# A linear-attention and mixture-of-experts block: the first tile's head and first two experts moved into the last attention slot

## The chip, the cores and the metric

The kernel runs on one core of one Trainium2 chip. The metric is the device time of one execution in microseconds (us), the median of several. The engines are named as in the profile: PE (matrix multiplications; PEld is its weight load, PEclk its granted clock as a share of full speed), DVE (elementwise work and reductions), ACT (activation functions and copies), POOL (elementwise work on SBUF) and SP (which issues the DMAs here). Each engine takes its own instructions in order; they meet at semaphores.

## The reference

Sixteen sequences of 512 rows with 128 features go through two halves, each with a residual and a layer norm:

```
x = layernorm(x + attention(x))      # per head: S = a_t * S + k_t v_t ; o_t = S q_t  (8 heads of 128)
h = x @ lin0 + b ; h = silu(h @ w1 + b1) * (h @ w2 + b2)
scores = softmax(h @ gate.T); top 4 of 8 experts, weights normalised to sum 1 (combine)
h = sum over experts combine[e] * (silu(h @ w1[e]) * (h @ w3[e])) @ w2[e]   + shared (two more blocks of 128)
h = h @ lin1 + b ; h = silu(h @ w1' + b1') * (h @ w2' + b2')
x = layernorm(x + h)
```

## The kernel before

**Attention.** It runs in 64 slots: 16 sequences (`b`), 4 pairs of heads each (`p`), `P = 4 b + p`. Slot P is a recurrence over block sizes: PE makes the scores of step j (`scores`), DVE scales q and k by products of gates (`grow`), PE makes the scores of step j+1 from them, up to j = 7. Between the scores, each engine's queue holds work of the neighbours: projections of slot P+1, and the state updates and outputs of slot P-1. In the last slot (P = 63) there is no next slot, so only the work of slot 62 stands between the scores. After it, PE drains slot 63: `transposes_of_k`, `state_updates`, `outputs` (lines 800 to 805), with ACT's `take_kT` and `first_states` (1083 to 1085) and DVE's `states` (1420) between them. `s_done` and `av_done` tell of states and of outputs. Then DVE does residual and layer norm of sequence 15 (`ln_halves`, `ln_variance`, `ln1_apply`, lines 1422 to 1424; POOL's `ln_rstd` between the last two).

**Feed-forward.** It runs in 16 tiles (n), one per sequence. The head of a tile is a chain across PE, ACT and DVE: `head_x` (four transposes, split into a high and a low part), `head_z` (six matmuls, Silu on ACT, product on DVE, which gives `xt32`), `head_xt` (high and low part of it), `head_gate` (eight matmuls), `logits`, `exp_logits`, `rank_experts`, `finish_ranks`, `choose` (which gives the expert weights `comb`), `weights_t` (four transposes on PE), `take_weights_t` (ACT copies them to `comb_t`). Then `spread_weights` on SP stores `comb_t` to DRAM and loads it back, spread over the partitions, in four DMAs into `cw` (`cw_in`).

A tile has ten experts (e): two shared, which need no weights, then eight routed. Per expert PE does `up` (three matmuls for g, three for u), ACT `silu_expert`, DVE `gate_expert` (a routed expert is first multiplied by its `cw`, line 1510, then by u, line 1517), ACT and POOL split the result (`high_gc`, `low_gc`), and three experts later PE does `down` (`LAG = 3`). Line 846 lets u of expert e wait for `gate_expert` of e-2. The head of tile n+1 and the tail of tile n-1 are spread over the experts of tile n: `head_x` after e = 0, `head_z` after 2, `head_gate` after 4, `choose` after 7, `weights_t` after 9.

**Around the change.** Tile 0 has no earlier tile. Its head runs by itself after attention: PE waits for the residual of sequence 15 (`res_done`, line 906, because the head writes the bank of the attention outputs), ACT for all outputs (line 1167), and DVE has its part behind the layer norm (1566 to 1572). `weights_t(0)` follows the up matmuls of e = 1 (line 892). The matmuls of three passes carry lines 539 to 541 wherever they are called.

Of the kernel before, what the change touches and what calls it, by code (L numbers as in the profile page):

```python
# [5 lines left out]
def gated_linear_attention_and_moe_block(  # L6
# [58 lines left out]
    C = 128  # L65
# [19 lines left out]
    with ctx:  # L85
# [112 lines left out]


# [139 lines left out]
        def _(sp):  # L339
# [121 lines left out]
        def _(pool):  # L461
# [39 lines left out]
            ln_rstd(B - 1)  # L501
# [21 lines left out]
        def _(pe):  # L523
# [166 lines left out]

            pe.wait_ge(ident_done, 2)
# [49 lines left out]
            def body(b, first=False, last=False):  # L741
                for p, P, has_prev, has_next in slots(b, first, last):
# [34 lines left out]
                    scores(par, P, 5)  # L777
                    if has_prev:
# [29 lines left out]
            def head_x(n):  # L808

                pe.wait_ge(nat_in, (n + 1) * 16)  # L810
                for c in range(NC):
                    mm = nc.tensor.transpose(h0_ps[:, c * C:(c + 1) * C], x_nat[:, c, :], ident[:, :])
                mm.then_inc(f_x1T, 1)

            def head_z(n):
                pe.wait_ge(a_x1T, n + 1)
                pe.wait_ge(v_x1T, n + 1)
                await_count(pe, v_h, n - 2)
                three_passes(h0_ps[:, :], lambda i: swf[i][:, 0:D], lambda i: x1T[i][:, :])
                three_passes(h1_ps[:, :], lambda i: swf[i][:, D:2 * D], lambda i: x1T[i][:, :]).then_inc(f_z, 1)  # L820

            def head_gate(n, par):

                pe.wait_ge(v_xt32, n + 1)
                await_count(pe, a_ct, n)
                for c in range(NC):
                    mm = nc.tensor.matmul(ct_ps[:, c * C:(c + 1) * C], xt32[:, c * C:(c + 1) * C], gate_t[:, :],
                                          start=True, stop=True)
                mm.then_inc(f_gate, 1)

            def weights_t(n):

                pe.wait_ge(v_comb, n + 1)
                for c in range(NC):
                    mm = nc.tensor.transpose(ct_ps[0:E, c * C:(c + 1) * C], comb[:, c, :], ident[:, :])
                mm.then_inc(f_ct, 1)

            def up(n, par, e):
                k = n * NE + e
                await_count(pe, a_sg, k - 1)  # L840
                if e == 0:
                    pe.wait_ge(a_xt, n + 1)
                    pe.wait_ge(v_xt, n + 1)
                three_passes(g_ps[e % 2][:, :], lambda i: ew1[i][:, expert(e) * FH:(expert(e) + 1) * FH],
                             lambda i: xt_sb[par][i][:, :]).then_inc(f_g, 1)
                await_count(pe, v_gu, k - 1)
                three_passes(u_ps[e % 2][:, :], lambda i: ew3[i][:, expert(e) * FH:(expert(e) + 1) * FH],
                             lambda i: xt_sb[par][i][:, :]).then_inc(f_u, 1)

            def down(n, par, e):  # L850

                pe.wait_ge(p_gc, n * NE + e + 1)
                if e == 0:
                    await_count(pe, a_r, n)
                    await_count(pe, v_r, n)
                three_passes(r_ps[:, :], lambda i: ew2[i][:, expert(e) * D:(expert(e) + 1) * D], lambda i: gc_part[i][(par * NE + e) % 4],
                             start=e == 0, stop=e == NE - 1).then_inc(f_down, 1)

            def tail_z(n):

                pe.wait_ge(a_r, n + 1)
                pe.wait_ge(v_r, n + 1)
                three_passes(h0_ps[:, :], lambda i: swf[i][:, 2 * D:3 * D], lambda i: r_sb[i][:, :])
                three_passes(h1_ps[:, :], lambda i: swf[i][:, 3 * D:4 * D], lambda i: r_sb[i][:, :]).then_inc(f_zo, 1)

            def tail_h(n):
                pe.wait_ge(v_h, n + 1)
                for c in range(NC):
# [741 lines left out]
```

## Time and profile before

| | us |
|---|---|
| median of 3 runs (range) | 1812.88 (1812.57 to 1818.45) |
| the profiled execution | 1823.8 |
| its span, first to last instruction | 1822.0 |
| attention, until the last output matmul | 1344.3 |
| from there to the first routed product of tile 0 | 23.3 |
| the 16 tiles from that product to the end | 454.4 |

Over the whole span PE is busy 93%, DVE 80%, ACT 59% and POOL 34%. The profiled execution is 0.6% longer than the median; differences are worked out on its time line and set against the median. In rows of busy time by stretch the columns are the stretch, its length, then busy us (and number of instructions) of PE, PEld, DVE, ACT and POOL, PEclk, the DMA engines' busy share and GB/s. In rows of a time line the columns are start, duration, engine, line, operation, output and inputs, shapes, count, and in brackets the idle time of the engine before it with what ended it.

### The profile page before, as it was taken

The numbers are of one execution on the slowest core, as the hardware profiler recorded it, in microseconds if no ns is written. First come the engines' busy times: TensorE is split into PE (matmuls) and PEld (weight loads), VectorE is DVE, ScalarE is ACT, GpSimd is POOL, SyncE is SP. The second block draws the span as 40 slices with busy tenths as digits, with TensorE's granted clock in tenths as the row PEclk, the third lists the DMA queues.
The fourth block names the chain that finished last, engine by engine and source line by source line (L and its number), as shares of the span: only waits on it lengthen the run. The fifth ranks groups of instructions, "written<-read, shape, count | busy, mean of one in ns | idle before, by whom it ended". The sixth has DMA issues, their size and how long they took to land.

```text
span 1822.0 us, 81575 instructions
## 1 busy us (share of the span) xinstructions
PE 1699.3 (93%) x35591; PEld 1401.9 (77%) x35591; DVE 1453.9 (80%) x3326; ACT 1074.1 (59%) x2352; POOL 610.8 (34%) x470
## 2 busy tenths in 40 slices
PE   6999999999999999999999999999978999999996
PEld 5888878878888788887887888878857777777775
DVE  4888788787878888787877887877857888888886
ACT  5666555655665556655665565655536666666663
POOL 3322232232322232232323222222204554555544
PEclk9999999999999999999999999999989999999998
DMA  7000000000000000000000000000002322223311
GB/s 215 4 9 10 3 10 3 10 4 10 4 9 10 3 9 4 9 4 9 3 10 9 4 9 4 9 4 9 4 14 98 116 82 94 105 71 117 103 67 64
DMA packets 38129, 60.80 MB, mean 33 GB/s; under 512 B 3080, under 2 KB 24848, under 8 KB 37776
## 3 DMA queue, kind: packets, MB, share of 16 engines
q1 hardware_dynamic: 37776, 55.59, 9.1%
q8 instruction: 283, 4.64, 1.1%
q14 instruction: 70, 0.57, 0.1%
HBM read 46.93 MB, written 4.46 MB: 28 GB/s over the span
## 4 chain that ended last, share of the span: by engine, by line
PE 68%; DVE 14%; issue 8%; ACT 5%; DMA 3%; DVEq 0%; POOL 0%; SPq 0%; ACTq 0%; POOLq 0%
PE bank L539 8%; PE bank L672 8%; PE bank L627 7%; PE bank L541 7%; PE bank L540 7%; PE bank L682 5%; PE bank L658 5%; PE bank L630 5%; PE bank L579 5%; PE bank L589 4%; PE bank L646 3%; DVE kt_sb L1510 3%; PE bank L615 3%; DVE v_sb L1517 3%; DMA ew_raw<-cw_dram 2%
## 5 line engine op out<-in xcount | busy, mean ns | idle before, releaser
L471 POOL TENSOR_TENSOR rn_sb<-ss_sb,expo 128x8 f32<-128x8 f32 x128 | 213.5, 1668 | 785.1 <-DVE ss_sb L1272 785.1
L1227 DVE TENSOR_TENSOR qq_sb<-qq_sb,tot_sb 128x512 f32<-128x512 f32 (+1 forms) x384 | 264.5, 689 | 188.1 <-PE bank L627 149.5
L1227 DVE TENSOR_TENSOR k_sb<-k_sb,tot_sb 128x512 f32<-128x512 f32 (+1 forms) x384 | 321.9, 838 | 5.3 <-PE bank L630 5.1
L997 ACT ACTIVATE at_sb<-diag_sb 32x256 f32<-32x256 f32 x256 | 106.0, 414 | 170.6 <-DVE diag_sb L1239 165.9
L972 ACT ACTIVATE v_sb<-bank,rn_sb 128x128 f32<-128x128 f32 x512 | 139.7, 384 | 83.0 <-PE bank L541 80.1
L627 PEld LDWEIGHTS bank<-qq_sb,k_sb 128*32 128x32 f32 x12288 | 128.7, 110 | 58.4 <-issue 43.6
L627 PE MATMUL bank<-qq_sb,k_sb 128*32 128x16 f32 x12288 | 149.8, 185 | 22.3 <-issue 20.5
L961 ACT ACTIVATE a_sb<-bank 128x512 f32<-128x512 f32 x128 | 76.5, 598 | 154.2 <-PE bank L541 145.6
L672 PE MATMUL bank<-v_sb,at_sb 128*128 128x128 f32 x1024 | 151.5, 291 | 5.0 <-issue 2.5
L539 PE MATMUL bank<-wg_hi,ew_hi 128*128 128x512 f32 x320 | 135.2, 423 | 20.1 <-DVE v_sb L1517 20.1
L507 POOL TENSOR_TENSOR wq_lo<-v_sb,wq_hi 128x512 fp32r<-128x512 f32 x80 | 111.9, 1403 | 114.4 <-ACT wq_hi L1120 114.4
L507 POOL TENSOR_TENSOR wk_lo<-v_sb,wk_hi 128x512 fp32r<-128x512 f32 x80 | 113.2, 1419 | 105.7 <-ACT wk_hi L1120 105.7
L314 POOL TENSOR_TENSOR tot_sb<-a_sb 128x512 f32<-128x512 f32 x64 | 89.8, 1403 | 160.3 <-ACT a_sb L961 125.0
L672 PEld LDWEIGHTS bank<-v_sb,at_sb 128*128 128x128 f32 x1024 | 127.1, 194 | 10.3 <-issue 5.8
L630 PE MATMUL bank<-qq_sb,k_sb 128*32 128x32 f32 (+1 forms) x3072 | 121.9, 208 | 8.5 <-issue 7.8
L630 PEld LDWEIGHTS bank<-qq_sb,k_sb 128*32 128x32 f32 (+1 forms) x3072 | 104.9, 122 | 30.3 <-issue 15.8
L540 PE MATMUL bank<-wg_lo,ew_hi 128*128 128x512 f32 x320 | 125.9, 393 | 0.0
L541 PE MATMUL bank<-wg_hi,ew_lo 128*128 128x512 f32 x320 | 125.8, 393 | 0.0
L579 PEld LDWEIGHTS bank<-ones_wide,sq_sb 128*32 128x32 f32 x8192 | 83.0, 111 | 52.9 <-issue 43.6
L1113 ACT ACTIVATE sq_sb<-bank 128x512 f32<-128x512 f32 x160 | 94.5, 591 | 44.5 <-PE bank L541 44.0
L682 PE MATMUL bank<-s_sb,qq_sb 128*128 128x128 f32 x768 | 113.5, 284 | 2.8 <-DVE s_sb L1265 2.2
L579 PE MATMUL bank<-ones_wide,sq_sb 128*32 128x1 f32 x8192 | 96.0, 172 | 19.8 <-issue 18.2
(191 smaller groups left out, 4291.0 us busy)
## 6 DMA issues: line engine op xcount, KB each, us to landing
ew_raw<-cw_dram SPq DMA_DIRECT2D x32, 768.0 KB, 6.4
x_nat<-in_L_attn_x_dram SPq DMA_DIRECT2D x16, 256.0 KB, 3.1
x_nat<-x_all SPq DMA_DIRECT2D x16, 256.0 KB, 2.5
ew_raw<-cw_dram SPq DMA_DIRECT2D x16, 256.0 KB, 3.7
e_sb<-cw_dram SPq DMA_DIRECT2D x16, 256.0 KB, 7.1
out_dram<-k_sb SPq DMA_DIRECT2D x16, 256.0 KB, 2.3
ew_raw<-in_L_ffn_exp_w_dram SPq DMA_DIRECT2D x3, 512.0 KB, 5.1
qq_sb<-in_L_attn_Wq_dram SPq DMA_DIRECT2D x1, 512.0 KB, 3.7
```

What stands on the lines that cost most here:

```text
L471: nc.gpsimd.tensor_tensor(rn_sb[par][:, i, :, :].rearrange("p h c -> p (h c)"), ss_sb[:, i * G:(i + 1) * G], expo[:, 0:G], ALU.pow).then_i ...
L507: nc.gpsimd.tensor_tensor(gc_part[1][(par * NE + e) % 4], gc[(par * NE + e) % 4], gc_part[0][(par * NE + e) % 4].bitcast(fp32), ALU.subtra ...
L539: nc.tensor.matmul(out_ap, stat(0), mov(0), start=start, stop=False)
L540: nc.tensor.matmul(out_ap, stat(0), mov(1), start=False, stop=False)
L541: return nc.tensor.matmul(out_ap, stat(1), mov(0), start=False, stop=stop)
L579: mm = nc.tensor.matmul((nb_ps, su_ps)[i][n * SB:(n + 1) * SB, col:col + 1], sq_sb[:, i * HP + h, lo:lo + SB], ones_wide[:, 0:1], start=Tr ...
L627: mm = nc.tensor.matmul(out[n * SB:(n + 1) * SB, g * HB:(g + 1) * HB], k_sb[par][:, left:left + SB], halves(qd_sb[par][:, left:left + SB], ...
L630: mm = nc.tensor.matmul(out[2 * m * n:2 * m * n + m, g * m:(g + 1) * m], k_sb[par][:, left:left + m], qd_sb[par][:, left + m:left + 2 * m] ...
L672: nc.tensor.matmul(y_ps[:, c * D:(c + 1) * D], at_sb[par][:, h * NC + c, :], v_sb[par][:, c, h * D:(h + 1) * D], start=p == 0 and h == 0 a ...
L682: mm = nc.tensor.matmul(y_ps[:, c * D:(c + 1) * D], qd_sb[par][:, lo:lo + C], s_sb[:, h, c - 1, :], start=False, stop=p == NP - 1 and h == ...
L972: last = nc.scalar.activation(v_sb[par][:, c, h * D:(h + 1) * D], pj[n][:, at:at + D], ACT.Copy, scale=rn_sb[par][:, 1, h, c:c + 1])
L1227: return nc.vector.tensor_tensor(view, view, by, ALU.mult)
```

## The change

Nothing is computed in another way; instructions move to other places of the five queues.

- The head of tile 0 stands in the last attention slot, between its scores, on PE, ACT and DVE. It uses banks 0, 1 and 5 in place of 4, 5 and 6 (`head_banks`), and `q_sb[0]` for `xt32` (`xt32_of`); none of these has a user left in that slot.
- The g matmuls of expert 0 stand there too; the g of expert 1, and u of both, stand among the transposes and state updates of the drain, followed by `weights_t(0)`, all ahead of the last outputs. On ACT `silu_expert(0, 0)` stands ahead of `first_states`, `silu_expert(0, 1)` and `take_weights_t(0)` behind it. On DVE the rest of the choice stands ahead of `states`, and the two `gate_expert` behind it, ahead of the layer norm of sequence 15.
- `ffn` of tile 0 begins at e = 2, and the steps of tile 1's head move there to later experts (`at_x` and so on).
- `ln1_apply` of sequence 15 moves to the end of tile 0, its `ln_rstd` behind `low_gc` of e = 1, and `load_x1` waits for its own sequence in place of all 16.

```diff
+        def head_banks(n):
+            return (banks[0], banks[1], banks[5]) if n == 0 else (h0_ps, h1_ps, ct_ps)
+        def xt32_of(n):
+            return q_sb[0][:, 0:T] if n == 0 else xt32
 # SP
                 if n > 0:
                     sp.wait_ge(f_x1T, n)
-                if n == 1:
-                    sp.wait_ge(x1_done, B)
+                    sp.wait_ge(x1_done, n + 1)
 # POOL
-            ln_rstd(B - 1)
...
                         low_gc(b + par, par, e)
+                        if e == 1 and first and par == 0:
+                            ln_rstd(B - 1)
 # PE
+                    end = last and p == NP - 1
                     if has_prev:
                         transposes_of_k(1 - par, P - 1, 0)
+                    if end:
+                        head_x(0)
...
                     scores(par, P, 4)
+                    if end:
+                        head_z(0)
                     if has_prev:
                         outputs_of_chunk(prev_p, P - 1, b if p else b - 1, 0)
...
                     scores(par, P, 5)
+                    if end:
+                        head_gate(0, 0)
                     if has_prev:
                         outputs_of_state(prev_p, P - 1, 0)
...
+                    if end:
+                        pe.wait_ge(e_lo, 3)
+                        up_gate(0, 0, 0)
                     scores(par, P, 7)
...
-            for h in range(HP):
-                transposes_of_k(P % 2, P, h, last=True)
+            transposes_of_k(P % 2, P, 0, last=True)
+            up_gate(0, 0, 1)
+            transposes_of_k(P % 2, P, 1, last=True)
             for h in range(HP):
                 state_updates(P % 2, P, h)
+                up_linear(0, 0, h)
+            weights_t(0)
             for h in range(HP):
                 outputs(NP - 1, P, B - 1, h)
...
+                    at_x, at_z, at_gate = (2, 3, 5) if n == 0 else (0, 2, 4)
                     for e in range(NE):
-                        up(n, par, e)
+                        if n > 0 or e >= 2:
+                            up(n, par, e)
...
-            pe.wait_ge(res_done, B)
-            head_x(0)
-            head_z(0)
-            head_gate(0, 0)
 # ACT
                     if has_prev and p == NP - 1:
                         take_kT(P - 1, 0)
+                    if end:
+                        head_x(0)
...
+                    if end:
+                        act.wait_ge(fold_bias, 1)
+                        head_z(0)
+                        head_xt(0, 0)
                     spread_diagonal(par, P)
                     take_scores_32(par, P)
+                    if end:
+                        exp_logits(0)
...
                 take_kT(B * NP - 1, h)
+            silu_expert(0, 0)
             first_states(B * NP - 1)
+            silu_expert(0, 1)
+            take_weights_t(0)
...
+                    at_x, at_z, at_xt, at_exp = (2, 3, 4, 6) if n == 0 else (0, 2, 3, 5)
...
-            act.wait_ge(av_done, B * NP * HP)
-            act.wait_ge(fold_bias, 1)
-            head_x(0)
-            head_z(0)
-            head_xt(0, 0)
-            exp_logits(0)
 # DVE
+                        if last and p == NP - 1:
+                            if j == 3:
+                                head_x(0)
+                            if j == 4:
+                                head_z(0)
+                            if j == 5:
+                                head_xt(0, 0)
+                            if j == 6:
+                                logits(0)
...
             P = B * NP - 1
+            rank_experts(0)
+            finish_ranks(0)
+            choose(0)
             states(P % 2, P)
+            for e in range(2):
+                gate_expert(0, 0, e)
             dve.wait_ge(av_done, B * NP * HP)
             ln_halves(B - 1, y3, x_rows(B - 1))
             ln_variance(B - 1)
-            ln1_apply(B - 1)
...
+                    at_x, at_z, at_xt, at_lg, at_rank, at_ranked, at_choice = range(2, 9) if n == 0 else (0, 2, 3, 4, 5, 6, 7)
...
+                        if e == 9 and n == 0:
+                            ln1_apply(B - 1)
...
-            head_x(0)
-            head_z(0)
-            head_xt(0, 0)
-            logits(0)
-            rank_experts(0)
-            finish_ranks(0)
-            choose(0)
```

## Rows read from the trace of the kernel before

**Rows 1.** Busy us (x instructions) of each engine in five stretches, and PEclk.

```profile
1318.00:1348.00 30.00, 21.21 (x440) 18.35 (x438) 16.91 (x49) 10.35 (x26) 1.01 (x1) 1.00 0.01 2
1321.90:1344.40 22.50, 17.30 (x396) 15.15 (x396) 11.86 (x32) 5.85 (x15) 0.00 (x0) 1.00 0.01 2
1344.40:1367.60 23.20, 15.80 (x62) 12.10 (x62) 10.44 (x33) 11.19 (x16) 3.60 (x3) 0.78 0.12 44
1348.20:1358.40 10.20, 7.00 (x20) 5.44 (x21) 4.52 (x13) 4.11 (x5) 0.00 (x0) 0.50 0.07 27
1446.90:1475.00 28.10, 26.96 (x125) 20.89 (x124) 24.28 (x51) 17.61 (x31) 15.36 (x12) 1.00 0.26 95
```

**Rows 2.** The chain of waits, 1344 to 1368: start, us, what.

```profile
1344.37 0.70 DVE res L1279
...
1346.70 0.17 DVE ve L1298
...
1347.98 1.11 DVE x_all L1303 x4
...
1349.84 0.77 PE bank L539
...
1361.32 0.58 ACT comb_t L1125
```

**Rows 3.** Time lines of DVE and PE at the first routed product.

```profile
1367.62 0.69 DVE L1510 TENSOR_TENSOR kt_sb<-sq_sb,ew_raw 128x512 f32<-128x512 f32 x1 [5.68 <-DMA ew_raw<-cw_dram]
...
1369.16 0.80 PE L539 MATMUL bank<-wg_hi,ew_hi 128*128 128x512 f32 x1 [2.60 <-DVE v_sb L1517]
```

**Rows 4.** Time line of PE, last slot and drain.

```profile
1323.71 0.55 PE L646 MATMUL bank<-ident,k_sb 128*128 128x128 f32 x3 [0.58 <-ACT kt_sb L979]
...
1337.98 0.55 PE L646 MATMUL bank<-ident,k_sb 128*128 128x128 f32 x3 [0.58 <-ACT kt_sb L979]
1338.36 1.68 PE L658 MATMUL bank<-v_sb,kt_sb 128*128 128x128 f32 x12
...
1341.83 0.94 PE L682 MATMUL bank<-s_sb,qq_sb 128*128 128x128 f32 x6 [0.90 <-DVE s_sb L1265]
```

**Rows 5.** Time line of PE in tile 0, at full clock.

```profile
1360.41 0.60 PE L835 MATMUL bank<-ident,comb 128*8 128x128 f32 x4
...
1362.24 0.39 PE L539 MATMUL bank<-xT_hi,swf_hi 128*128 128x512 f32 x1
...
1363.63 0.40 PE L539 MATMUL bank<-wg_hi,ew_hi 128*128 128x512 f32 x1
...
1371.88 1.14 PE L827 MATMUL bank<-gate_t,k_sb 128*128 128x128 f32 x8
```

**Rows 6.** Time line of DVE, last slot and tile 0.

```profile
1329.75 1.12 DVE L1265 SCALAR_TENSOR_TENSOR s_sb<-s_sb,tot_sb,bank 128x128 f32<-128x128 f32 x4
...
1369.02 0.75 DVE L1436 SCALAR_TENSOR_TENSOR k_sb<-bank,swf_b,qq_sb 128x512 f32<-128x512 f32 x1
...
1371.97 1.75 DVE L1510 TENSOR_TENSOR kt_sb<-sq_sb,ew_raw 128x512 f32<-128x512 f32 x1
...
1383.54 0.18 DVE L1488 SCALAR_TENSOR_TENSOR picked<-rank,ex 128x32 f32<-128x32 f32 x1
...
1384.19 0.19 DVE L1496 TENSOR_TENSOR comb<-picked,rden 128x32 f32<-128x32 f32 x1
...
1392.47 1.65 DVE L1510 TENSOR_TENSOR kt_sb<-sq_sb,ew_raw 128x512 f32<-128x512 f32 x1 [2.03 <-DMA ew_raw<-cw_dram]
```

**Rows 7.** Time line of ACT, drain of slot 63 and tile 0.

```profile
1340.08 0.45 ACT L987 ACTIVATE s_sb<-bank 128x128 f32<-128x128 f32 x2 [1.02 <-PE bank L658]
...
1357.12 1.28 ACT L1113 ACT_TABLE_LOAD   x1
1358.41 0.60 ACT L1113 ACTIVATE sq_sb<-bank 128x512 f32<-128x512 f32 x1
...
1386.38 0.57 ACT L1125 ACTIVATE comb_t<-bank 8x512 f32<-8x512 f32 x1
```

More of the change, by code:

```diff
@@ L688, in outputs, with head_x, head_z @@
                 outputs_of_state(p, P, h)
+            def head_x(n):
+                pe.wait_ge(nat_in, (n + 1) * 16)
+                if n == 0:
+                    pe.wait_ge(pj_evac, B * NP * 8)
+                for c in range(NC):
+                    mm = nc.tensor.transpose(head_banks(n)[0][:, c * C:(c + 1) * C], x_nat[:, c, :], ident[:, :])
+                mm.then_inc(f_x1T, 1)
+            def head_z(n):
+                pe.wait_ge(a_x1T, n + 1)
+                pe.wait_ge(v_x1T, n + 1)
+                await_count(pe, v_h, n - 2)
+                if n == 1:
+                    pe.wait_ge(a_ct, 1)
+                three_passes(head_banks(n)[0][:, :], lambda i: swf[i][:, 0:D], lambda i: x1T[i][:, :])
+                three_passes(head_banks(n)[1][:, :], lambda i: swf[i][:, D:2 * D], lambda i: x1T[i][:, :]).then_inc(f_z, 1)
@@ new lines, in head_gate, with weights_t @@
+            def head_gate(n, par):
+                pe.wait_ge(v_xt32, n + 1)
+                await_count(pe, a_ct, n)
+                for c in range(NC):
+                    mm = nc.tensor.matmul(head_banks(n)[2][:, c * C:(c + 1) * C], xt32_of(n)[:, c * C:(c + 1) * C], gate_t[:, :],
+                                          start=True, stop=True)
+                mm.then_inc(f_gate, 1)
+            def weights_t(n):
+                pe.wait_ge(v_comb, n + 1)
+                for c in range(NC):
+                    mm = nc.tensor.transpose(head_banks(n)[2][0:E, c * C:(c + 1) * C], comb[:, c, :], ident[:, :])
+                mm.then_inc(f_ct, 1)
@@ new lines, in tail_z, with tail_h @@
+            def tail_z(n):
+                pe.wait_ge(a_r, n + 1)
+                pe.wait_ge(v_r, n + 1)
+                three_passes(h0_ps[:, :], lambda i: swf[i][:, 2 * D:3 * D], lambda i: r_sb[i][:, :])
+                three_passes(h1_ps[:, :], lambda i: swf[i][:, 3 * D:4 * D], lambda i: r_sb[i][:, :]).then_inc(f_zo, 1)
+            def tail_h(n):
+                pe.wait_ge(v_h, n + 1)
+                for c in range(NC):
+                    mm = nc.tensor.transpose(h0_ps[:, c * C:(c + 1) * C], h_sb[:, c * C:(c + 1) * C], ident[:, :])
+                mm.then_inc(f_hT, 1)
@@ L815, in head_z @@
[L815 to L864, printed above, removed]
@@ L1009, in take_scores_64, with head_x, head_z, head_xt @@
                 nc.scalar.activation(at_sb[par][0:64, :, 64:128], s[0:64, :, :], ACT.Copy).then_inc(sc_act, 1)
+            def head_x(n):
+                act.wait_ge(f_x1T, n + 1)
+                await_count(act, f_z, n)
+                nc.scalar.activation(x1T[0][:, :], head_banks(n)[0][:, :], ACT.Copy).then_inc(a_x1T, 1)
+            def head_z(n):
+                act.wait_ge(f_z, n + 1)
+                await_count(act, v_xt32, n)
+                nc.scalar.activation(s1, head_banks(n)[0][:, :], ACT.Silu, bias=swf_b[:, 0:1]).then_inc(a_s1, 1)
+            def head_xt(n, par):
+                act.wait_ge(v_xt32, n + 1)
+                await_count(act, f_u, (n - 1) * NE)
+                nc.scalar.activation(xt_sb[par][0][:, :], xt32_of(n), ACT.Copy).then_inc(a_xt, 1)
+            def exp_logits(n):
+                act.wait_ge(v_lg, n + 1)
+                await_count(act, v_comb, n)
+                nc.scalar.activation(ex[:, :, :], lg[:, :, :], ACT.Exp).then_inc(a_ex, 1)
+            def silu_expert(n, e):
+                k = n * NE + e
+                act.wait_ge(f_g, k + 1)
+                await_count(act, v_gu, k - 1)
+                nc.scalar.activation(sg[e % 2], g_ps[e % 2][:, :], ACT.Silu).then_inc(a_sg, 1)
+            def high_gc(n, par, e):
+                k = n * NE + e
+                act.wait_ge(v_gu, k + 1)
+                await_count(act, f_down, k - 3)
+                nc.scalar.activation(gc_part[0][(par * NE + e) % 4], gc[(par * NE + e) % 4], ACT.Copy).then_inc(a_gc, 1)
+            def take_weights_t(n):
+                act.wait_ge(f_ct, n + 1)
+                await_count(act, ct_out, n * 16)
+                nc.scalar.activation(comb_t[:, :], head_banks(n)[2][0:E, :], ACT.Copy).then_inc(a_ct, 1)
+            def take_r(n):
+                act.wait_ge(f_down, (n + 1) * NE)
+                await_count(act, f_zo, n)
+                nc.scalar.activation(r_sb[0][:, :], r_ps[:, :], ACT.Copy).then_inc(a_r, 1)
+            def tail_z(n):
+                act.wait_ge(f_zo, n + 1)
+                await_count(act, v_h, n)
+                nc.scalar.activation(s2, h0_ps[:, :], ACT.Silu, bias=swf_b[:, 2:3]).then_inc(a_s2, 1)
             take_xT(0)
@@ L1046, in body @@
                     par = p % 2
+                    end = last and p == NP - 1
                     if has_prev and p == NP - 1:
                         take_kT(P - 1, 0)
+                    if end:
+                        head_x(0)
                     if has_next:
@@ L1313, in ln1_apply, with head_x, head_z @@
                 ln_apply(b, lambda c: x_all[:, bass.ds(b * NC + c, 1), :].rearrange("p o d -> p (o d)"))
+            def head_x(n):
+                dve.wait_ge(a_x1T, n + 1)
+                nc.vector.tensor_tensor(x1T[1][:, :], head_banks(n)[0][:, :], x1T[0][:, :].bitcast(fp32), ALU.subtract).then_inc(v_x1T, 1)
+            def head_z(n):
+                dve.wait_ge(a_s1, n + 1)
+                await_count(dve, a_xt, n)
+                await_count(dve, f_gate, n)
+                nc.vector.scalar_tensor_tensor(out=xt32_of(n), in0=head_banks(n)[1][:, :], scalar=swf_b[:, 1:2], in1=s1,
+                                               op0=ALU.add, op1=ALU.mult).then_inc(v_xt32, 1)
```

258 lines of the change are left out of this document (113 added, 145 removed).

## The prediction

> **What bounds the kernel now.** I read the busy time by stretch first. In the feed-forward tiles PE is nearly full: 26.96 of 28.10 us in a settled tile. The last attention slot with its drain is not: PE 17.30 of 22.50, DVE 11.86, ACT 5.85, because nothing of a next slot fills the waits of the recurrence. Behind it come 23.2 us in which PE is busy 15.80, at a mean clock of 0.78 [rows 1]. The chain of waits, second, says what those 23.2 us are: residual and layer norm of sequence 15 from 1344.37 to 1349.1, then the head of tile 0 from 1349.84, hop by hop, until ACT copies the expert weights at 1361.32 [rows 2]. Third, the time line at the end of that chain: DVE stood 5.68 us until the weights came back from DRAM and began the first routed product at 1367.62; PE stood 2.60 us behind it [rows 3]. So what ends last there is not an engine but one chain: outputs of slot 63, layer norm, head, weights, DMA. Nothing in tile 0's head needs sequence 15; only queue order and the bank of the outputs put it there.
>
> **The change, part by part.**
>
> *Where the weights are ready.* All is set on the profiled time line. Before, PE ended the state updates of slot 63 at 1338.36 + 1.68 = 1340.04 [rows 4]. Ahead of `weights_t(0)` its queue now also holds `head_x` (four transposes, as `weights_t`: 0.60), `head_z` (six matmuls: 1363.63 - 1362.24 = 1.39), `head_gate` (1.14) and the up of two experts (twice six: 2.78) [rows 5]. Sum 5.91, at full clock. Four waits of PE take some of it, because work now stands where PE waited for ACT or DVE: 0.58 ahead of the second transposes of slot 62, 0.42 and 0.63 ahead of the scores of steps 5 and 6, 0.58 ahead of the second transposes of slot 63 (first and last of the four in [rows 4]); together 2.21. The wait ahead of the first transposes of slot 63 stays, since nothing new stands behind the last scores.
>
> The change adds one wait on PE that I count: `head_gate` needs `xt32`, which DVE makes behind the state products of slot 62; these take 1.12 and the product itself 0.75 [rows 6]. At worst PE waits for both, 1.87; at best for nothing. Between its six matmuls and the gate PE has outputs and a score, so I take 0.45. Queued behind that wait on PE are `outputs_of_state` of slot 62 and the scores of step 6, for which DVE waits. So PE reaches `weights_t` at 1340.04 + 5.91 - 2.21 + 0.45 = 1344.2 and ends it at 1344.8.
>
> ACT comes to the same time by another way. `take_kT` of head 1 ended at 1340.08 - 1.02 = 1339.06 [rows 7]. Of the sum above, 4.52 (without the u matmuls) stand ahead of its transposes: 1339.06 + 4.52 - 2.21 + 0.45 = 1341.8. Then ACT has a table load 1.28, `silu_expert` 0.60, `first_states` 0.45, another `silu_expert` 0.60 [rows 7], and is free at 1344.75. I take 1344.9 for the weights' copy in place of 1361.32 [rows 2]: 16.4 us earlier. The bounds: 14.2 if none of the four waits takes anything, 17.3 if the gate does not wait and half a us of my durations is the drain of a group's last matmul, which the next one overlaps.
>
> The table load stands ahead of `first_states`, for which DVE's `states` and the outputs of slot 63 wait, and here the trace and the notes differ. In the trace the load takes 1.28 us and the Silu starts 0.01 us behind it [rows 7]. The Trainium skill (ScalarE: Activation LUTs, What ACT_TABLE_LOAD costs) adds a drain of about 1.38 us to every switch and advises to do all calls of one table set together, which the move of an Exp and a Silu between the copies of the slot does not. By that rule the copy would come 1.4 us later and the kernel take 1799.9; the row has no such drain, so it stands outside the sum.
>
> The rest of the move costs nothing. The choice on DVE, from the end of the last `grow` on, stands ahead of `states`, which wait for `first_states` anyway (DVE busy only 11.86 of 22.50 there [rows 1]); if it did not fit, the outputs of slot 63 would be late by what sticks out. `head_x` and `head_xt` on DVE lie in its waits for scores. SP has `load_x1(1)` ahead of `spread_weights(0)` as before, and its wait is met earlier.
>
> *Weights to the first product.* From the copy to the product it was 1367.62 - 1361.32 = 6.30; in the next tile 1392.47 - 1386.38 = 6.09 [rows 2, 3, 6, 7]. Unchanged: first product at 1351.2. What is next late: DVE's layer norm of sequence 15 now stands ahead of that product. PE's outputs of slot 63 took 1344.37 - 1340.04 less a wait of 0.90 [rows 2, 4], that is 3.43, and end at 1344.8 + 3.4 = 1348.2; residual to variance took 1344.37 to 1346.87, 2.5 [rows 2], so DVE is free at 1350.7. That is half a us ahead of the weights: the layer norm is hidden, barely.
>
> *Tile 0.* PE then has e = 2 and 3 done, as before. But `head_x(1)` on DVE now stands behind the first routed expert (it was at e = 0, ahead of the wait), and PE stands at `head_z(1)` for it. After the weights DVE needs two products, the low part, PE six matmuls, ACT a Silu, DVE 0.75, before expert 4: 1.4 + 0.7 + 1.4 + 0.6 + 0.75 and 0.4 for five hand-overs, 5.3 us, against 1371.97 - 1367.62 = 4.35 before [rows 6]. That is +1.0; with the six matmuls at the low clock (first of six 0.77 against 0.39 [rows 2, 5]) +2.4. And `choose(1)` stands behind expert 8: before, the choice took 1383.54 to 1384.38, and the copy at 1386.38 waited for expert 8 [rows 6, 7]; now 0.9 us of choice and 0.6 of `weights_t` follow expert 8 in place of one copy of 0.6: +0.9. Sum +1.9 to +3.3; waits of DVE for ACT in the middle of the tile may take up to 1.4 of it, so from +0.5. I take 2.0. `ln1_apply` (1.11 [rows 2]) moves to where DVE waited 2.03 us for tile 1's weights [rows 6]: nothing; 1.1 if that cover is gone.
>
> *Sum.* -16.4 + 2.0 = -14.4. The span goes from 1822.0 to 1807.6, the profiled execution from 1823.8 to 1809.4. The median of before is 10.9 us under its profiled execution; a difference of 14 us scales by 0.6%, so the median goes from 1812.88 to **1798.5**.
>
> **The rivals.**
>
> *Tile 0 pays back more.* PE stands some 1.4 us ahead of `head_z(1)`. If that brings the low clock for as long as the stretch of 10.2 us at 0.50 [rows 1], up to 5.1 us of matmul time is lost; with 0.9 for the choice and 1.1 for the layer norm the loss is 7.1, not 2.0: 1803.6. For it: behind the wait of 2.60 the first matmul took 0.80, as at the low clock [rows 2, 3]. Against: the wait is shorter now.
>
> *The hops are not hidden.* In-order queues could expose the head inside the slot: it took 1349.84 to 1361.32, 11.5 us. With the up matmuls 2.8 and `head_x` 0.6 the copy would come at 1340.04 + 14.9 = 1354.9, 6.4 us earlier; less 2.0 gives 4.4, 1808.5; with the residual moving too and both bounds bad it is level, about 1811. A head that cannot run in the slot at all (a semaphore met too late) ends in this case too. For it: every hop has a partner on another in-order queue. Against: three of four hops have a score between them.
>
> *Slower: the clock falls in the slot.* One mechanism: new waits on PE in the last slot bring it to 1.2 GHz there. A group of matmuls then takes up to twice as long (0.77 against 0.39). The slot's 17.30 us [rows 1] and the 5.91 added would grow by up to 23.2. The sign turns when more than 14.4 us of that work runs low; all of it low gives 1798.5 + 23.2 = 1821.7. Against: from 1318 to 1348 the clock stayed at 1.00 with PE busy 21.21 of 30.00 [rows 1], and the change fills waits there.
>
> **How the numbers follow.** The forecast gets 0.81, tile 0 paying back more 0.08, hops not hidden 0.07, slower 0.04. The forecast's own bounds are -17.3 + 0.5 and -14.2 + 3.7: 1796.1 to 1802.4. The range takes in the first rival and, below, a tile 0 without the low clock behind that wait: 1794.0 to 1804.0. Within 0.3% (5.4 us, about what a measurement of this kernel can tell from no change) lies half of the hops case and a sliver of the clock's: 0.05. Faster: 0.81 + 0.08 + 0.03 = 0.92. Slower by more: 0.03.
>
> **What would show it.** Right: the copy to `comb_t` near 1345, the last output matmul near 1348 (it was 1344.3), the first routed product near 1351, from there to tile 1's first routed product 26 to 28.5 us (24.85 before), later tiles as before; clock 1.00 through the slot. Wrong: a first product held by the layer norm instead of the DMA; waits of PE over 1 us ahead of `head_gate` or `head_z(0)`; a low clock between 1325 and 1348; a gain that shrinks again after tile 1.

## The result, and the profile after

| us | before | after |
|---|---|---|
| median of 19 runs each, run beside one another | 1818.69 | 1807.41 |
| range | 1811.96 to 1827.27 | 1799.86 to 1815.41 |
| profiled execution / its span | 1823.8 / 1822.0 | 1805.21 / 1803.5 |
| first scores of slot 63, from the span's start | 1321.89 | 1313.51 |

The ratio is 0.9933, with an interval of 0.9918 to 0.9949: the change takes 12.2 us (9.3 to 14.9) off 1818.69. The median of 1807.4 lies above the predicted 1798.5 and outside the range of 1794.0 to 1804.0, while the predicted gain of 14.4 us (ratio 0.9921) lies inside the interval.

The two spans differ by 18.5 us, but 8.4 of these arise ahead of slot 63, where both kernels do the same. So all that follows counts from the first score matmul of slot 63 (the last row of the table), to three marks: the copy of tile 0's weights to `comb_t`, the first routed product of a tile, and the `comb` of tile 3. From there both kernels go on with a `comb` every 27.9 us, but for a few longer gaps: one of 29.6 us in before, two in after, all at full clock. So 10.1 of the 12.3 us below are left at the end of these two spans. Such gaps come and go in one kernel: of two executions of the repaired kernel below, e7 has two and e10 none.

| us from the first scores of slot 63 | before | after | gain |
|---|---|---|---|
| copy of the weights | 39.43 | 22.31 | 17.1 |
| first routed product of tile 0 | 45.73 | 29.19 | 16.5 |
| first routed product of tile 1 | 70.58 | 57.91 | 12.7 |
| `comb` of tile 3 | 116.95 | 104.66 | 12.3 |

The gain at the last mark, the `comb` of tile 3, is that of the ratio. Busy time by stretch, after: the slot with its drain, from there to the first routed product, tile 0, a settled tile, and 3.3 us within tile 0 (columns as in [rows 1]).

```profile
1313.50:1339.20 25.70, 22.57 (x431) 19.73 (x432) 17.82 (x47) 13.95 (x26) 1.22 (x1) 1.00 0.04 14
1339.20:1342.70 3.50, 3.50 (x18) 2.87 (x18) 3.33 (x12) 2.32 (x4) 1.35 (x2) 1.00 0.66 214
1342.70:1371.40 28.70, 23.63 (x103) 18.55 (x102) 20.11 (x38) 15.38 (x26) 14.09 (x10) 0.94 0.31 107
1426.30:1454.50 28.20, 27.08 (x125) 20.93 (x125) 24.22 (x50) 17.71 (x30) 15.47 (x12) 1.00 0.25 93
...
1362.80:1366.10 3.30, 3.30 (x11) 2.59 (x9) 2.19 (x6) 0.61 (x2) 1.47 (x1) 0.50 0.04 10
```

The slot holds 5.27 us more work of PE than in [rows 1] (22.57 for 17.30) and is only 3.20 longer; its clock stayed at 1.00. The 23.2 us at 0.78 behind it are 3.50 now, with PE full. But in the 28.70 us of tile 0 PE stands for 5.07, where it stood 3.0 of 24.85 before, and the last row has it at half its clock. The time line of after shows the places, by engine:

```profile
1324.31 1.16 PE L723 MATMUL bank<-gate_t,qq_sb 128*128 128x128 f32 x8 [1.35 <-DVE qq_sb L1360]
1335.18 0.60 PE L731 MATMUL bank<-ident,comb 128*8 128x128 f32 x4
1338.36 0.83 PE L689 MATMUL bank<-s_sb,qq_sb 128*128 128x128 f32 x6
1344.89 0.48 PE L546 MATMUL bank<-xT_hi,swf_hi 128*128 128x512 f32 x1 [1.80 <-issue]
1362.59 0.89 PE L731 MATMUL bank<-ident,comb 128*8 128x128 f32 x4 [3.18 <-DVE comb L1422]
```

```profile
1321.49 1.28 ACT L1050 ACT_TABLE_LOAD   x1 [2.92 <-PE bank L548]
1322.78 0.69 ACT L1050 ACTIVATE qq_sb<-bank,swf_b 128x512 f32<-128x512 f32 x1
1333.16 1.28 ACT L1067 ACT_TABLE_LOAD   x1
1334.45 0.60 ACT L1067 ACTIVATE sq_sb<-bank 128x512 f32<-128x512 f32 x1
1335.82 0.59 ACT L1079 ACTIVATE comb_t<-bank 8x512 f32<-8x512 f32 x1
...
1363.52 0.59 ACT L1079 ACTIVATE comb_t<-bank 8x512 f32<-8x512 f32 x1 [1.08 <-PE bank L731]
```

```profile
1323.50 0.75 DVE L1360 SCALAR_TENSOR_TENSOR qq_sb<-bank,swf_b,qq_sb 128x512 f32<-128x512 f32 x1 [1.29 <-ACT qq_sb L1050]
...
1341.22 1.22 DVE L1327 TENSOR_SCALAR mean<-lt 128x4 f32<-128x4 f32 x1
1342.62 0.17 DVE L1333 TENSOR_TENSOR ve<-lt 128x4 f32<-128x4 f32 x1
1342.70 0.69 DVE L1436 TENSOR_TENSOR kt_sb<-sq_sb,ew_raw 128x512 f32<-128x512 f32 x1
...
1344.10 0.68 DVE L1353 TENSOR_TENSOR xT_lo<-bank,xT_hi 128x512 fp32r<-128x512 f32 x1
...
1347.95 0.68 DVE L1436 TENSOR_TENSOR kt_sb<-sq_sb,ew_raw 128x512 f32<-128x512 f32 x1
...
1362.34 0.19 DVE L1422 TENSOR_TENSOR comb<-picked,rden 128x32 f32<-128x32 f32 x1
...
1371.42 0.69 DVE L1436 TENSOR_TENSOR kt_sb<-sq_sb,ew_raw 128x512 f32<-128x512 f32 x1 [1.27 <-ACT sq_sb L1067]
```

Four readings. The gate of tile 0 waits 1.35 us in the slot for DVE's product of 1323.50, and that waited for ACT, whose table load for the head's Silu waits 2.92 for the six matmuls and only then takes its 1.28. The first routed product (1342.70) follows the layer norm's last step without a gap: the 5.68 us of waiting for the weights in [rows 3] are gone, and DVE is what it waits for. In tile 0 PE stands 1.80 ahead of tile 1's `head_z`, whose low part DVE makes at 1344.10, behind the product, and 3.18 ahead of tile 1's `weights_t`, for a `comb` of 1362.34. Neither wait is in the time line of before: the row of `head_z` at 1362.24 in [rows 5] has no idle time ahead of it, nor has this one of `weights_t`:

```profile
1384.47 0.60 PE L835 MATMUL bank<-ident,comb 128*8 128x128 f32 x4
```

### The profile page after: what moved, and what is told of

It reads as the page before. It is cut to its first block, busy times and chain, and to the rows that moved or that the text cites. A ratio compares the mean times of both kernels' runs of the same rounds, so it can differ in the third digit from the quotient of the medians.

```text
span 1803.5 us, 81592 instructions
## 1 busy us (share of the span) xinstructions
PE 1688.6 (94%) x35591; PEld 1393.0 (77%) x35591; DVE 1455.2 (81%) x3326; ACT 1075.4 (60%) x2352; POOL 611.6 (34%) x470
## 4 chain that ended last, share of the span: by engine, by line
PE 70%; DVE 13%; issue 8%; ACT 6%; DMA 3%; DVEq 0%; POOL 0%; SPq 0%; ACTq 0%; POOLq 0%
PE bank L546 8%; PE bank L679 8%; PE bank L548 7%; PE bank L547 7%; PE bank L634 7%; PE bank L689 6%; PE bank L665 5%; PE bank L637 5%; PE bank L586 5%; PE bank L596 4%; PE bank L653 3%; DVE kt_sb L1436 3%; PE bank L622 3%; DVE v_sb L1443 2%; ACT v_sb L1002 2%
## 5 line engine op out<-in xcount | busy, mean ns | idle before, releaser
L665 PE MATMUL bank<-v_sb,kt_sb 128*128 128x128 f32 x768 | 112.7, 283 | 0.0
```

The source lines that it names most:

```text
L665: mm = nc.tensor.matmul((su_ps, kt_ps)[h][:, c * D:(c + 1) * D], kt_sb[:, h, c, :], v_sb[par][:, c, h * D:(h + 1) * D], start=True, stop=True)
```

## The experiments

All counted from the first scores of slot 63, one profiled execution each. The middle columns are the length of tile 0 (between the first routed products of tiles 0 and 1), its clock, and the waits of PE ahead of tile 0's gate, tile 1's `head_z` and tile 1's `weights_t`.

| kernel | first product | tile 0 | clock | gate / head_z / weights_t | `comb` of tile 3 |
|---|---|---|---|---|---|
| before | 45.73 | 24.85 | .93 | 1.56 / 0 / 0 | 116.95 |
| e1_same | 45.82 | 25.51 | .87 | 1.56 / 0 / 0 | 117.28 |
| e5_late_head | 45.20 | 30.08 | .89 | 1.56 / 4.83 / 3.17 | 121.65 |
| after | 29.19 | 28.72 | .94 | 1.35 / 1.80 / 3.18 | 104.66 |
| e9_changed_again | 29.83 | 31.24 | .84 | 1.35 / 2.43 / 3.18 | 107.80 |
| e6_head_only | 28.57 | 29.39 | .94 | 1.35 / .56 / 3.17 | 104.69 |
| e2_bias_early | 27.86 | 29.89 | .89 | .01 / 1.79 / 3.18 | 104.49 |
| e3_steps_earlier | 29.24 | 27.38 | .94 | 1.35 / 1.83 / 0 | 103.43 |
| e4_low_part_first | 29.79 | 23.73 | 1.00 | 1.34 / .39 / 0 | 100.42 |
| e7_all_three | 28.50 | 23.78 | 1.00 | 0 / .38 / 0 | 99.15 |
| e10_all_three_again | 28.46 | 24.16 | 1.00 | .01 / .39 / 0 | 99.28 |
| e8_and_variance | 27.72 | 25.17 | 1.00 | .01 / 0 / 0 | 99.70 |

**The level: e1_same.** The kernel before, unchanged, against itself.

> The kernel before, unchanged, timed against itself. Theory: the level of the time wanders from execution to execution, because PE in the attention part is sometimes stopped for about 1 us by 'issue' and its clock then falls for a stretch of 3.4 us; single times spread over some 15 us, go up as the mean granted clock goes down, and their median lies near 1818, not at the 1812.9 of the three runs that the prediction took as its base. The ratio is 1 within 0.3%. Rival: the level is steady in one session and the three runs were made under other conditions; then the times lie within 3 us of each other, whatever the clock.

Measured: 1818.32 (1807.58 to 1820.30, 12 runs) beside 1818.74 (1812.84 to 1826.32, 17 runs), ratio 0.9991 (0.9972 to 1.0011). One kernel spreads over more than 12 us, and its middle is near 1818.5 here; beside e9 and e10 it was 1822.79 (17 runs). The three runs before the prediction (1812.88, 1812.57, 1818.45) had two from the lower end.

**The places in tile 0: e5_late_head.** The kernel before, with tile 1's head at the experts at which the change has it, and nothing in the slot. On PE (ACT and DVE likewise, each step one expert later or, for `head_x`, two):

```diff
-                        if e == 0 and has_next:
+                        if e == (2 if n == 0 else 0) and has_next:
                             pe.wait_ge(v_xt32, n + 1)
...
-                        if e == 2 and has_next:
+                        if e == (3 if n == 0 else 2) and has_next:
                             head_z(n + 1)
```

> The kernel before with nothing moved into the last slot, but with the steps of tile 1's head in tile 0 at the later experts that the change gives them (head_x 2, head_z 3, gate 5, exp 6, choose 8). Theory: the loss in tile 0 belongs to these places and not to the slot: from the first routed product of tile 0 to that of tile 1 it takes 28 to 29 us (24.9 and 25.5 in two executions of before), PE waits about 3 us for comb ahead of weights_t(1), and from the start of slot 63 to comb of tile 3 it takes 120.5 to 122 in place of 117.0. Rival: the loss comes from what the change puts into tile 0 otherwise (ln1_apply, the layer norm ahead of the product); then 25 to 26 and 117 to 118.

Measured: one time of 1824.92; `comb` of tile 3 at 121.65, 4.7 later than before and 4.4 later than in e1. Tile 0 took 30.08, more than the 28 to 29 expected. The waits of PE are those of after, the first of them larger, since DVE stands at the first routed product for the weights meanwhile, as in [rows 3]:

```profile
1367.10 0.77 PE L539 MATMUL bank<-xT_hi,swf_hi 128*128 128x512 f32 x1 [4.83 <-DVE xT_lo L1429]
...
1386.15 0.60 PE L835 MATMUL bank<-ident,comb 128*8 128x128 f32 x4 [3.17 <-DVE comb L1496]
```

So the loss in tile 0 belongs to these places and not to the work in the slot.

**What in the slot pays: e6_head_only.** The changed kernel with the head alone in the slot; both shared experts are back in `ffn`.

```diff
-            up_gate(0, 0, 1)
             transposes_of_k(P % 2, P, 1, last=True)
             for h in range(HP):
                 state_updates(P % 2, P, h)
-                up_linear(0, 0, h)
             weights_t(0)
...
-                        if n > 0 or e >= 2:
-                            up(n, par, e)
+                        up(n, par, e)
```

> The changed kernel with the head of tile 0 in the last slot, but experts 0 and 1 back in the feed-forward part (their twelve matmuls, both Silu and both products come after the outputs of slot 63, and the Silu's table load with them). Theory: the weights are copied some 2.5 to 4 us sooner after the start of slot 63 (22.3 in the changed kernel), because 2.8 us of matmuls, a table load and two Silu no longer stand ahead; but layer norm and two experts then stand ahead of the first routed product, on DVE and PE, so that from the start of slot 63 to it takes 29 to 31 us (29.2 in the changed kernel): the head alone brings nearly the whole gain. Rival: the experts in the slot are most of it; then 32 us or more.

Measured: one time of 1805.61. The copy comes 1.5 us sooner than in after (20.81), where 2.5 to 4 were expected; the first product comes 0.62 sooner, and the last mark is at 104.69 where after has 104.66. In these two executions the head alone is the whole gain, and the two experts in the slot bring nothing. No run has the head alone together with the three edits below. In e6 PE does the two experts behind `weights_t(0)` and the last outputs, so that the first product waits for a Silu (first row), and in tile 0 PE stands 3.82 us, where it stands 5.07 in after:

```profile
1343.10 1.40 DVE L1429 TENSOR_TENSOR kt_sb<-sq_sb,ew_raw 128x512 f32<-128x512 f32 x1 [0.58 <-ACT sq_sb L1063]
...
1343.10:1372.50 29.40, 25.58 (x113) 20.17 (x112) 20.83 (x38) 16.97 (x29) 15.88 (x12) 0.94 0.29 103
```

One row bears on the layer norm too. The mean that took 1.22 in after (1341.22) takes 0.17 here, where POOL has no instruction beside it:

```profile
1340.80 0.17 DVE L1320 TENSOR_SCALAR mean<-lt 128x4 f32<-128x4 f32 x1
```

**The wait at the gate: e2_bias_early.** ACT's wait for the bias, which stood between the last slot's instructions and the head's Silu, moves ahead of the first sequence.

```diff
                     if end:
-                        act.wait_ge(fold_bias, 1)
                         head_z(0)
...
+            act.wait_ge(fold_bias, 1)
             body(0, first=True)
```

> The changed kernel with ACT's wait for fold_bias taken out of the last slot and put ahead of the attention loop. In the changed kernel the Silu's table load stood behind the wait for the head_z matmuls (2.92 us idle, then 1.28 of load), and PE waited 1.35 us ahead of head_gate. Theory: two waits ahead of one ACTIVATE put the load behind them; with one wait the load comes ahead of it, xt32 1.2 us sooner, PE's wait ahead of head_gate falls to 0.1 to 0.3, and from the start of slot 63 to the first routed product it takes 28.0 to 28.6 us in place of 29.2. Rival: the load is bound to its ACTIVATE however many waits there are; then nothing moves (29.2, wait of 1.35).

Measured: one time of 1805.09. The table load no longer waits for the matmuls; it runs while PE makes them:

```profile
1322.15 1.28 ACT L1050 ACT_TABLE_LOAD   x1
...
1325.01 0.69 ACT L1050 ACTIVATE qq_sb<-bank,swf_b 128x512 f32<-128x512 f32 x1 [1.58 <-PE bank L548]
```

The same shows in before, where the wait for the bias stood ahead of `head_x`: the load was over long before the matmuls for which the Silu waited.

```profile
1346.51 1.28 ACT L1096 ACT_TABLE_LOAD   x1
1352.78 0.69 ACT L1096 ACTIVATE qq_sb<-bank,swf_b 128x512 f32<-128x512 f32 x1 [4.99 <-PE bank L541]
```

The gate's wait falls from 1.35 to 0.01 and the first product comes 1.33 sooner, a little more than the 0.6 to 1.2 expected. In this execution tile 0 gives 1.17 of it back: its clock is .89 where after has .94, since the low clock behind the wait of 3.18 lasted 6.8 us in place of 3.4. The last mark is unmoved (104.49).

**The two waits of tile 0: e3_steps_earlier and e4_low_part_first.** In tile 0, e3 puts tile 1's gate, and all that follows it up to the choice, one expert earlier (PE and DVE shown, ACT likewise):

```diff
-                    at_x, at_z, at_gate = (2, 3, 5) if n == 0 else (0, 2, 4)
+                    at_x, at_z, at_gate = (2, 3, 4) if n == 0 else (0, 2, 4)
...
-                    at_x, at_z, at_xt, at_lg, at_rank, at_ranked, at_choice = range(2, 9) if n == 0 else (0, 2, 3, 4, 5, 6, 7)
+                    at_x, at_z, at_xt, at_lg, at_rank, at_ranked, at_choice = (2, 3, 4, 4, 5, 6, 7) if n == 0 else (0, 2, 3, 4, 5, 6, 7)
```

e4 has this too, and DVE makes tile 1's low part ahead of the first routed product:

```diff
+                        if n == 0 and e == at_x:
+                            head_x(n + 1)
                         if n > 0 or e >= 2:
                             gate_expert(n, par, e)
-                        if e == at_x and has_next:
+                        if n > 0 and e == at_x and has_next:
```

> The changed kernel with the steps of tile 1's head in tile 0, from the gate on, at the experts where the kernel before has them (gate and logits after expert 4, exp and ranking 5, finish 6, choose 7 in place of 5, 6, 7, 8); head_x and head_z stay where the change put them. In the changed kernel PE waits 3.18 us for comb ahead of weights_t(1), its clock falls, and from the first routed product of tile 0 to that of tile 1 it takes 28.7 us (24.9 before). Theory: most of this loss is the place of choose behind expert 8; expected 26 to 27 us, no wait of PE over 1 us ahead of weights_t(1). Rival: it is head_x(1) on DVE behind the first routed expert and the late head_z(1); then still 28 or more.

> As the kernel with the earlier steps, and DVE's part of head_x(1) ahead of the first routed expert in place of behind it. Theory: the wait of PE ahead of head_z(1) (1.80 us in the changed kernel) falls under 0.6; from the first routed product of tile 0 to that of tile 1 a further 0.7 to 1.5 us less than with the earlier steps alone, 25 to 26 us. From the start of slot 63 to comb of tile 3, 104.7 us in the changed kernel and 117.0 before, 101 to 102. Rival: DVE, which is at the layer norm until the weights are there, is the bound, and the part only changes places: then no less than with the earlier steps alone.

Measured: one time each, 1806.90 and 1800.26. With e3 the wait of 3.18 is gone, but tile 0 still takes 27.38 (26 to 27 expected), and the last mark gains only 1.2. With e4 it gains 3.0 more, to 100.42 (101 to 102 expected), and the first product of tile 0 is only 0.55 later than in e3. In this order the low part behind the first routed product brings more than the choice, which had been expected the other way. How the 4.2 us divide between the two is not shown, as no run moves the low part alone: in after the clock fell behind the wait of 3.18 and not behind the 1.80 at `head_z`, in e3 it fell behind the 1.83 at `head_z`. So e3 took a wait away, and the low clock stayed, at another place. In e4 PE and DVE stand like this:

```profile
1344.65 0.47 PE L546 MATMUL bank<-xT_hi,swf_hi 128*128 128x512 f32 x1 [0.39 <-issue]
```

```profile
1343.87 0.68 DVE L1353 TENSOR_TENSOR xT_lo<-bank,xT_hi 128x512 fp32r<-128x512 f32 x1
1344.47 0.68 DVE L1436 TENSOR_TENSOR kt_sb<-sq_sb,ew_raw 128x512 f32<-128x512 f32 x1
```

Tile 0 by stretch, in e3 and then in e4:

```profile
1348.00:1375.40 27.40, 24.43 (x106) 19.12 (x105) 21.36 (x39) 15.89 (x27) 14.06 (x11) 0.94 0.27 89
```

```profile
1344.50:1368.20 23.70, 22.40 (x104) 17.85 (x105) 20.42 (x38) 15.64 (x26) 12.86 (x11) 1.00 0.26 90
```

The 3.70 us between them are 2.03 of PE's busy time, for the most part the price of the low clock (3.4 us of e3's tile at 0.50), and 1.67 of its waits.

**The changed kernel again, and all three edits: e9_changed_again, e7_all_three, e10_all_three_again.** e7 and e10 are one kernel, e2 and e4 together. e9 and e10 ran beside the same runs of before.

> The changed kernel once more, on the same chip and beside the same runs of before as the next one. Theory, from the start of slot 63 to comb of tile 3 (104.7 against 117.0 and 117.3): a gain of 12.3 to 12.6 us, ratio 0.9932, and again 104.4 to 104.9 in the trace. Rival: the 12.2 us were a matter of the days' level, and the gain is nearer to the 14.4 predicted; ratio 0.992 and 102.5.

> The changed kernel with the early wait for fold_bias, the earlier steps of tile 1's head and the low part ahead of the first routed expert together. Theory: the parts add up, 1.3 us from the table load and 4.2 from tile 0: from the start of slot 63 to comb of tile 3 it takes 98.5 to 100 us (117.0 before, 104.7 in the changed kernel), a gain of 17 to 18.5 us, ratio to before 0.9895 to 0.991. Rival: with the table load gone the layer norm of sequence 15 on DVE is the bound of the first routed product and tile 0 gives the rest back; then 100 to 101 and a ratio of 0.991 to 0.9925.

> The kernel with all three repairs once more, beside the changed kernel. Theory: 5.5 us faster than it, ratio to before 0.990 (gain 17.8 to 18.1 us by the trace), from the start of slot 63 to comb of tile 3 99.0 to 99.4. Rival: the trace's 5.5 us do not reach the time; ratio within 0.001 of that of the changed kernel.

Measured: e9 1812.68 (1803.54 to 1821.41, 12 runs), ratio 0.9941 (0.9921 to 0.9961); e7 1800.03 (6 runs), ratio 0.9904 (0.9876 to 0.9933); e10 1805.80 (1798.85 to 1807.36, 6 runs), ratio 0.9909 (0.9887 to 0.9931). The edits add up: the last mark is 5.5 us ahead of after in e7 and 5.4 in e10. By the ratios the repaired kernel lies 16.6 to 17.5 us under the kernel before. Run beside one another, e10 has a median 6.9 us under that of e9, though the two intervals overlap by 0.001. e9's profiled execution came out at neither of the two values thought likely: its tile 0 took 31.24. PE and the stretch, in e9:

```profile
1353.51 0.47 PE L546 MATMUL bank<-xT_hi,swf_hi 128*128 128x512 f32 x1 [2.43 <-issue]
...
1372.76 1.02 PE L731 MATMUL bank<-ident,comb 128*8 128x128 f32 x4 [3.18 <-DVE comb L1422]
```

```profile
1351.30:1382.60 31.30, 25.82 (x101) 20.41 (x102) 20.44 (x38) 15.42 (x26) 12.88 (x10) 0.84 0.32 108
```

Here the low clock followed both waits (3.4 and 6.8 us at 0.50); in after only the second, for 3.4 us. Nearly the same wait at `head_z` had the low clock behind it in e3 (1.83) and not in after (1.80) or e2 (1.79). Tile 0 took 28.72, 29.89 and 31.24 in after, e2 and e9, at clocks of .94, .89 and .84; with both waits repaired it took 23.73, 23.78 and 24.16 (e4, e7, e10), at 1.00.

**The layer norm: e8_and_variance.** All three edits, and `ln_variance(15)` behind expert 3 of tile 0, with POOL's `ln_rstd` behind expert 4.

```diff
             ln_halves(B - 1, y3, x_rows(B - 1))
-            ln_variance(B - 1)
...
+                        if e == 3 and n == 0:
+                            ln_variance(B - 1)
```

> As the kernel with all three, and the variance of sequence 15's layer norm (seven small DVE operations, of which one took 1.22 us beside a POOL operation) moved from ahead of the first routed product to behind expert 3, POOL's power with it behind expert 4. Theory: in the changed kernel the first routed product started without any idle time behind that variance, so the layer norm holds it, not the DMA; without it the product comes when the weights land, 0.3 to 1.2 us sooner, and the variance finds room in tile 0: from the start of slot 63 to comb of tile 3 another 0.3 to 1 us less. Rival: DVE is full in tile 0, and what is moved there comes back in the time to comb of tile 1: no change to that of tile 3 (within 0.2 us).

Measured: 1801.90 (6 runs), ratio 0.9908 (0.9881 to 0.9936). The first product comes 0.78 sooner than in e7 and now waits for the weights, though little:

```profile
1347.88 0.69 DVE L1436 TENSOR_TENSOR kt_sb<-sq_sb,ew_raw 128x512 f32<-128x512 f32 x1 [0.19 <-DMA ew_raw<-cw_dram]
```

Tile 0 is 1.39 longer and the last mark 0.55 later, where a gain of 0.3 to 1 us or no change was expected. DVE does the same work where it has no idle time, between the products of experts 3 and 4, and the mean takes 1.14 us there, again beside a POOL operation (see the last section). In time e8 and e7 are not told apart.

## Why the prediction was right in its mechanism and outside its range

**The level (the step that failed).** "The median of before is 10.9 us under its profiled execution ... so the median goes from 1812.88 to 1798.5." The step took three runs for the level; two of them came from the lower end, by chance as far as the runs tell. The median of 19 is 1818.69, 5.8 higher, and 1823.8 was an ordinary execution (the runs of before go up to 1827.27). The same sum from 1818.7 gives 1804.3. Of the 8.9 us by which 1798.5 misses 1807.4, 5.8 are this and, by the medians, 3.1 are a gain of 11.3 in place of 14.4 (2.2, if one goes by the ratio). The range was made of terms and rivals alone; the three runs, which lay 5.9 us apart, would have told that the base needs a term too. Moved up by 5.8, the same range would be 1799.8 to 1809.8 and hold the result.

**Where the weights are ready: right, by errors that cancel.** Predicted 16.4 sooner; the copy came 17.1 sooner and the first product 16.5. PE reached `weights_t` 21.67 after the slot's first scores (1335.18), 22.3 by the sum. Its parts were off. From the first scores to `weights_t` PE was busy 18.57 us, and 13.76 before up to the end of the state updates (1321.89 to 1339.88): the work added was 4.81 and not 5.91, off by twice the sum's own doubt (half a us of drains). PE's waits were 4.23 before and 3.10 after, of which 1.35 are the new one ahead of the gate: the old ones shrank by 2.5 and not 2.2, and the added wait was 1.35, not 0.45.

**The added wait: the wrong partner.** The sum set the gate's wait down to DVE's state products of slot 62. In the rows ACT's table load ends last, which the prediction counted for the experts' Silu and forgot for the head's own. e2 shows its price: 1.33 us.

**Table load: the row was right.** In the trace the load of 1.28 us is followed by its Silu after 0.01 (1333.16, 1334.45), as in [rows 7]. The rule of the Trainium skill (ScalarE: Activation LUTs, What ACT_TABLE_LOAD costs) with its drain does not show here.

**"The layer norm is hidden, barely": not hidden.** By the sum DVE was free 28.8 after the slot's first scores (1350.7 - 1321.9) and the weights there at 29.3. Measured: DVE free at 29.19, and the product behind it without a gap. With the variance out of the way in e8, the product still came 6.76 us after the copy, now held by the weights, where [rows 2, 3] have 6.30; and in e9 the weights came 0.56 behind the layer norm. So the two ends are level within some tenths, and either can be the last.

**Tile 0: the term that was mis-sized.** Predicted 2.0, from 0.5 to 3.7 (the working gives 3.3, or 4.4 with `ln1_apply` uncovered; the 3.7 stands in no sum of it). Measured 3.87 to tile 1's first routed product, 4.2 to the last mark (16.5 - 12.3), and more in e9. Both places were named, and as far as the copy of tile 1's weights their prices were right: the product of expert 4 (1347.95) came 5.25 us after the first, 5.3 by the sum, and the copy (1363.52) came 20.81 after it where it had come 18.76, so 2.05 later, 1.9 by the sum. The step "waits of DVE may take up to 1.4 of it" took nothing that shows.

What failed is the way from that copy to tile 1's first product. The prediction let it stay as it was, at 6.09 us, with the DMA as the last to arrive; it became 7.91, and the product waited 1.27 us for ACT's Silu (1371.42), not 2.03 for the DMA as in [rows 6]. PE had stood 3.18 us ahead of `weights_t(1)` and then had 3.4 us at 0.50, so PE's own queue, through the Silu, ended last. The sum had counted the low clock only on the six matmuls behind `head_z(1)`, and nothing on PE behind the choice. The other executions agree: five with the wait of 3.18 have 7.9 to 9.0 us from the copy to that product, seven without it 5.7 to 6.2.

Over the whole tile the clock is not what sets after apart from before, since before had as much of it at 0.50, behind its wait of 2.60 [rows 3]:

```profile
1368.60:1372.00 3.40, 2.84 (x7) 2.26 (x8) 3.29 (x6) 2.38 (x4) 1.76 (x2) 0.50 0.90 346
```

The 3.87 us are 2.06 more of PE's waits and 1.81 more of its busy time. Most of the latter is `head_z(1)`, 1.39 by the prediction's row, which had stood ahead of tile 0's first product. `ln1_apply` at the end of the tile cost nothing: tile 1's product still waits 1.27, for ACT.

**The rivals.** *Tile 0 pays back more* is what happened in part: its mechanism, the low clock behind the wait at `head_z(1)`, shows in e9, at 6.4 us more than before in place of 7.1. In after itself no low clock stands behind that wait. That its 1803.6 is nearer to the result than the forecast is the level: by the ratio 12.2 us were gained, and the forecast's 14.4 is nearer to this than the rival's 9.3. *The hops are not hidden* fell: the copy at 22.31 leaves none of the head behind the slot. *The clock falls in the slot* fell: 1.00 over 25.70 us. The sign was right, since the whole interval lies below 0.997.

## What to carry to other kernels

When a chain is pulled ahead, price the waits that it leaves in the stage it lands in, on every queue that stands and not only along the chain, and with the low clock that can follow for several us: here work, waits and clock in that stage took 4.2 of 16.5 us, and two changes of order (the next tile's low part ahead of the product that waits, the choice one expert earlier) gave it back. Where ACT had two waits ahead of an operation, its table load stood behind both, and with the one that was long met taken earlier it ran during the other (1.33 us). A median of three runs is a base with its own spread, and the range needs a term for it.

## What the runs showed of the hardware

**A small DVE operation beside POOL.** The mean of the layer norm, 128 x 4 elements, took 1.22 us in after (1341.22) and 0.17 in e6. In after this POOL operation ran beside it, and they end together, at 1342.42 and 1342.44:

```profile
1341.12 1.30 POOL L512 TENSOR_TENSOR wq_lo<-v_sb,wq_hi 128x512 fp32r<-128x512 f32 x1 [1.87 <-ACT wq_hi L1074]
```

The Trainium skill (SBUF — State Buffer, Who interferes with whom) says that a `tensor_scalar` which takes the port pair shared with GpSimd is held until the other's whole instruction is over. The two rows agree, and so do the other profiles: in eight executions the mean began 0.1 to 0.2 us behind such a POOL operation, took 1.14 to 1.24 and ended with it; in the four without one beside it (before, e1, e5, e6) it took 0.17. No run here shows which mode the operation had. This is a us on the path to the first product that no row of before shows.

**The low clock in attention, and the spread of the runs.** In attention, too, there are stretches at 1.2 GHz, five of 3.4 us in the profiled execution of before and two in that of after, each behind a wait of PE of 0.8 to 1.6 us that the profile puts down to "issue". The last of before, by stretch:

```profile
1310.60:1314.00 3.40, 2.45 (x95) 2.13 (x84) 3.11 (x8) 0.86 (x3) 1.48 (x2) 1.00 0.03 7
1314.00:1317.40 3.40, 3.40 (x44) 3.01 (x43) 2.79 (x5) 1.68 (x5) 2.10 (x2) 0.50 0.02 5
```

The largest such waits of before, from 60 to 1321 us (us in total, times, longest):

```profile
PE bank L627 <- issue: 18.2, 27, 1.2
PE bank L579 <- issue: 15.7, 22, 1.1
```

Over the 19 runs of the changed kernel the time falls as the mean granted clock rises (1799.86 at 0.995, 1815.41 at 0.984; correlation -0.94); over the 12 of e1 less closely (-0.60). So part of the spread of 1% goes with the clock. The gaps of 29.6 us between two `comb`, in tiles at full clock, are another part: from the `comb` of tile 3 to that of tile 15 the repaired kernel took 339.0 us in e7 and 335.7 in e10. What brings these gaps and the "issue" waits no run here tells.
